# A graph network kernel: the passage from node steps to edge tail reordered

**Trace summary.** The page is one execution under the profiler, slowest core; times in us unless marked ns, Lnnn a source line. Parts: engine busy times, 40 slices in busy tenths (PEclk is TensorE's granted clock), DMA queues, the critical chain, the costliest instruction groups (busy, mean ns, idle before and its releaser), DMA issues.

```text
span 3192.6 us, 54796 instructions
## 1 busy us (share of the span) xinstructions
PE 3089.7 (97%) x14711; PEld 2567.1 (80%) x14711; DVE 2010.9 (63%) x4460; ACT 2145.7 (67%) x3830; POOL 1454.2 (46%) x1294
## 2 busy tenths in 40 slices
PE   2899999999999999999999999999999999996998
PEld 2788888888888888888888888888888888885998
DVE  4556666666666666666666666666666666655997
ACT  3677777777777777777777777777777777653443
POOL 4334444444444444444444444444444444324776
PEclk9999999999999999999999999999999999998999
DMA  4234433344334443344333443334433333327896
GB/s 142 48 87 117 121 104 106 112 121 120 99 104 119 121 117 98 107 121 121 111 101 110 121 121 105 103 113 121 120 100 104 110 112 107 81 82 239 267 265 192
DMA packets 389766, 388.76 MB, mean 122 GB/s; under 512 B 31434, under 2 KB 283360, under 8 KB 389690
## 3 DMA queue, kind: packets, MB, share of 16 engines
q1 hardware_dynamic: 347076, 305.95, 31.9%
q0 software_dynamic: 39200, 76.39, 9.6%
q10 hardware_dynamic: 3414, 5.58, 0.5%
HBM read 189.31 MB, written 199.20 MB: 122 GB/s over the span
## 4 chain that ended last, share of the span: by engine, by line
PE 95%; issue 1%; DMA 1%; POOL 1%; ACTq 0%; ACT 0%; SPq 0%; DVE 0%; POOLq 0%; DVEq 0%
PE bank L1307 33%; PE bank L1297 33%; PE bank L1239 12%; PE bank L1316 8%; PE bank L556 3%; PE bank L546 1%; PE bank L1281 1%; PE bank L1324 1%; DMA own<-in_x,dst_all 0%; PE bank L1267 0%; DMA agg_table<-e_sum,rep_all 0%; DMA own_table<-own 0%; ACTq L829 0%; DMA nat_i<-in_src 0%; PE bank L1266 0%
## 5 line engine op out<-in xcount | busy, mean ns | idle before, releaser
L784 POOL TENSOR_TENSOR h_lo<-h,h_hi 128x512 fp32r<-128x512 f32 x392 | 506.4, 1292 | 1493.8 <-ACT h_hi L927 1493.8
L1297 PE MATMUL bank<-a_hi,w_lo 128*128 128x512 f32 x1568 | 617.5, 394 | 0.0
L1297 PE MATMUL bank<-a_hi,w_hi 128*128 128x512 f32 x1568 | 616.3, 393 | 0.7 <-DVE h L1169 0.7
L1307 PE MATMUL bank<-h_hi,w_lo 128*128 128x512 f32 x1568 | 616.0, 393 | 0.0
L1307 PE MATMUL bank<-h_hi,w_hi 128*128 128x512 f32 x1568 | 613.5, 391 | 0.0
L1297 PE MATMUL bank<-a_lo,w_hi 128*128 128x512 f32 x1568 | 613.1, 391 | 0.0
L1307 PE MATMUL bank<-h_lo,w_hi 128*128 128x512 f32 x1568 | 611.4, 390 | 0.0
L922 ACT ACTIVATE ex<-ex 128x512 f32<-128x512 f32 x392 | 247.8, 632 | 337.6 <-DVE ex L1162 337.6
L927 ACT ACTIVATE h_hi<-h 128x512 fp32r<-128x512 f32 x392 | 247.8, 632 | 298.9 <-DVE h L1169 298.9
L1162 DVE TENSOR_SCALAR ex<-bank 128x512 f32<-128x512 f32 x392 | 270.3, 689 | 212.0 <-ACT bank L917 211.4
L1169 DVE SCALAR_TENSOR_TENSOR h<-ex,bank 128x512 f32<-128x512 f32 x392 | 268.9, 686 | 207.1 <-ACT ex L922 206.2
(11 more groups left out here) (159 smaller groups left out, 5607.1 us busy)
## 6 DMA issues: line engine op xcount, KB each, us to landing
z_table<-z_out SPq DMA_DIRECT2D x392, 256.0 KB, 5.0
own_table<-own SPq DMA_DIRECT2D x98, 320.0 KB, 2.2
x_in<-in_x SPq DMA_DIRECT2D x98, 256.0 KB, 5.3
agg_in<-agg_table SPq DMA_DIRECT2D x98, 256.0 KB, 3.6
x_res<-in_x SPq DMA_DIRECT2D x98, 256.0 KB, 4.4
out<-x_res SPq DMA_DIRECT2D x98, 256.0 KB, 2.1
z_out<-own_table SPq DMA_DIRECT2D x98, 256.0 KB
agg_table<-zeros SPq DMA_DIRECT2D x88, 256.0 KB
```

The lines of the kernel that those rows point to most:

```text
L784: pool.tensor_tensor(h2_lo[:, q, c, :], h2[:, c % 2, :], h2_hi[:, q, c, :].bitcast(F32), ALU.subtract)\
L1297: last = pe.matmul(Y[c % 2][:, :], W[2][a][:, k * H + c * P:k * H + (c + 1) * P], A1[b][:, q, k, :], start=(k == 0 and m == 0), stop=(k == ...
L1307: last = pe.matmul(Z[c % 2][:, :], W[3][a][:, k * H + c * P:k * H + (c + 1) * P], H2[b][:, q, k, :], start=(k == 0 and m == 0), stop=(k == ...
```

**Starting point.**

- time, median of 3 runs: 3189.68 us (3189.66 to 3191.77)
- profiled execution, own time: 3194.36 us
- its span in the trace: 3192.6 us
- PE busy / PEld / DVE / ACT / POOL: 97% / 80% / 63% / 67% / 46%
- PE's share of the chain that ended last: 95%

**Computes.**

```python
h  = relu(layernorm(x))
h  = h + segment_sum(h[src], dst)
h  = elu(relu(h @ w1 + b1) @ w2 + b2)           # 128 -> 512 -> 512
h2 = h + segment_sum(h[src], dst)
out = relu(h2 @ w3 + b3) @ w4 + b4              # 512 -> 512 -> 128
x + out
```

**Change tried.**

- Layer 3 of the last node tile writes four banks instead of two in turn, so its four products follow each other; layer 4 of the last two tiles comes behind them.
- The z store of the last tile is issued as two transfers from SyncE and two from ScalarE.
- `win_rows` is written in step 5, and the first three rows of the tail are loaded before the last z store.
- The last four destination tiles get a buffer each. Their x gathers go mostly ahead of the tail, their z gathers behind the first four source gathers; their additions and stores go to the tail's steps 12 to 19.
- In a tail step VectorE makes the equality matrices before the low part, not after it.
- The node loop ends two steps earlier, and what these steps did is written out in the order below; the tail's first 23 steps instead of 15 are written out.

```diff
+        def ZB(n, k):
+            return banks[(2, 3, 0, 1)[k]] if isinstance(n, int) and n == T - 1 else Z[k % 2]
...
-            for i in range(LOOP1, T + 2):
+            for i in range(LOOP1, T):
...
-        T_FIRST, T_LOOP0 = -3, 12
+        T_FIRST, T_LOOP0 = -3, 20
...
-        LATE_OWN = {"gather": {0: TE2 - 3, 3: TE2 - 2, 6: TE2 - 1},
-                    "add": {0: TE2 - 4, 2: TE2 - 3, 5: TE2 - 2, 8: TE2 - 1},
-                    "store": {1: TE2 - 4, 3: TE2 - 3, 6: TE2 - 2, 9: TE2 - 1}}
+        LATE = range(TE2 - 4, TE2)
+        LATE_OWN = {"x": {0: [TE2 - 3]}, "z": {0: [TE2 - 4, TE2 - 3], 1: [TE2 - 2], 2: [TE2 - 1]},
+                    "add": {12: TE2 - 4, 14: TE2 - 3, 16: TE2 - 2, 18: TE2 - 1},
+                    "store": {13: TE2 - 4, 15: TE2 - 3, 17: TE2 - 2, 19: TE2 - 1}}
+        late_own = [own[:, 0, :], own[:, 1, :], h0[:, :, :].rearrange("p q f -> p (q f)")[:, 0:W],
+                    agg_in[:, :, :].rearrange("p q f -> p (q f)")[:, 0:W]]
...
+        def store_z_parts(engine, n, q, parts):
+            engine.wait_ge(z_flipped, KC * (n + 1))
+            if isinstance(n, int) and n == T - 1:
+                engine.wait_ge(z_stored[1 - q], z_filled(T - 2, 1 - q))
+            base = N - ROWS if isinstance(n, int) and n == T - 1 else n * ROWS
+            for f in parts:
+                rows = z_table[bass.ds(base, ROWS), f * P:(f + 1) * P]
+                engine.dma_start(rows.rearrange("(g b j) c -> b j g c", b=Q, j=SUB),
+                                 z_out[f * Q:(f + 1) * Q, q, :].rearrange("b (j g c) -> b j g c", j=SUB, g=4))\
+                      .then_inc(z_stored[q], 16)
...
-            sp.wait_ge(window_ready, 1)
-            sp.dma_start(win_rows.rearrange("(t c) -> t c", c=P), nat[0:TE4, 4, :]).then_inc(rows_stored, 16)
-            sp.wait_ge(rows_stored, 32)
...
+            def late_store(e, q):
+                sp.wait_ge(own_added, e + 1)
+                sp.dma_start(own_table[bass.ds(e * P, P), :], late_own[e - LATE[0]]).then_inc(late_stored[e - LATE[0]], 16)
...
         def tail_pool(...):
             def step(s, r, summed, rows, chained):
-                if s in LATE_OWN["gather"] and not chained:
-                    own_gather(LATE_OWN["gather"][s], LATE_OWN["gather"][s] % 2)
                 e, r3 = s + 3, (r + 3) % 4
                 if t_exists(e):
                     wait(pool, t_lo, e - 3)
                     pool.indirect_dma_start(g_in[r3], None, summed,
...
+                if not chained:
+                    for part in ("x", "z"):
+                        for late in LATE_OWN[part].get(s, []):
+                            late_gather(late, part)
...
         def tail_dve(...):
+            def late_add(e, q):
+                j = e - LATE[0]
+                dve.wait_ge(late_got[j], 32)
+                dve.tensor_tensor(late_own[j], late_own[j], b34_row[:, :], ALU.add).then_inc(own_added, 1)
...
                 if t_exists(s):
-                    dve.wait_ge(t_hi, s + 1)
-                    dve.tensor_tensor(g_lo[r], g_in[r], g_hi[r].bitcast(F32), ALU.subtract).then_inc(t_lo, 1)
                     dve.wait_ge(t_row[r], filled4(s, r))
                     wait(dve, t_sum_ps, s - 3)
...
                     last.then_inc(t_eq, 1)
+                    dve.wait_ge(t_hi, s + 1)
+                    dve.tensor_tensor(g_lo[r], g_in[r], g_hi[r].bitcast(F32), ALU.subtract).then_inc(t_lo, 1)
...
             node_loop(sp, step)
-            tail_sync(sp, own_store)
+            store_z(T - 2, T % 2)
+            load_res(T - 2, T % 2)
+            load_res(T - 1, 1 - T % 2)
+            own_part(sp, general_case, own_store, T - 6, T % 2)
+            sp.wait_ge(rows_stored, 32)
+            sp.wait_ge(e_compared, TE2)
+            with sp.If(general_case < 1):
+                for e in range(3):
+                    window_row(e, e)
+            store_z(T - 1, 1 - T % 2, parts=(0, 1))
+            store_out(T - 2, T % 2)
+            own_part(sp, general_case, own_store, T - 5, 1 - T % 2)
+            store_out(T - 1, 1 - T % 2)
+            tail_sync(sp, own_store, window_row)
...
+            def late_gather(e, part):
+                j = e - LATE[0]
+                if j < 2 and part == "x":
+                    pool.wait_ge(own_stored[e % 2], filled(e, e % 2) - 16)
+                if j >= 2 and part == "x":
+                    pool.wait_ge(hT_ps, T)
+                rows, table = (late_own[j][:, 0:H], z_table) if part == "z" else (late_own[j][:, H:W], x)
+                pool.indirect_dma_start(rows, None, table, bass.IndirectOffsetOnAxis(ap=dst_all[:, e:e + 1], axis=0))\
+                    .then_inc(late_got[j], 16)
...
-                for i in range(FIRST, T + 2):
+                for i in range(FIRST, T + 1):
                     step(i, i % 2, True)
+                for e in LATE:
+                    if e not in LATE_OWN["x"][0]:
+                        late_gather(e, "x")
...
             node_loop(act, step)
+            relu_3(T - 2, 3)
+            upper_3(T - 2, 3)
+            relu_3(T - 1, 0)
+            upper_3(T - 1, 0)
+            relu_3(T - 1, 1)
+            store_z_parts(act, T - 1, (T - 1) % 2, (2, 3))
+            bias_4(T - 2)
+            upper_3(T - 1, 1)
+            relu_3(T - 1, 2)
+            upper_3(T - 1, 2)
+            relu_3(T - 1, 3)
+            upper_3(T - 1, 3)
+            bias_4(T - 1)
...
             node_loop(dve, step)
+            flip_z(T - 2, 3, T % 2)
+            low_3(T - 2, 3)
+            own_part(dve, general_case, own_add, T - 6, T % 2)
+            for k in range(KC):
+                flip_z(T - 1, k, 1 - T % 2)
+            low_3(T - 1, 0)
+            add_res(T - 2, T % 2)
+            for k in range(1, KC):
+                low_3(T - 1, k)
+            own_part(dve, general_case, own_add, T - 5, 1 - T % 2)
+            add_res(T - 1, 1 - T % 2)
...
             node_loop(pe, step)
+            for c in range(KC):
+                layer3(T - 1, c, 1 - T % 2)
+            layer4(T - 2, 3)
+            transpose_out(T - 2, T)
+            for k in range(KC):
+                layer4(T - 1, k)
+            transpose_out(T - 1, T)
```

More of the change, by code:

```diff
@@ L212, in gnn_kernel @@
         own_stored = [sem(f"own_stored{q}") for q in range(2)]
+        late_got = [sem(f"late_got{j}") for j in range(4)]
+        late_stored = [sem(f"late_stored{j}") for j in range(4)]
         t_row = [sem(f"t_row{r}") for r in range(4)]
@@ L350, in gnn_kernel, with tail_sync @@
         CHAIN_END = 16 * TE2
-        def tail_sync(sp, own_store):
+        def store_z_parts(engine, n, q, parts):
[8 more added lines that the diff above has]
+                      .then_inc(z_stored[q], 16)
+        def tail_sync(sp, own_store, window_row):
             general_case = is_general(sp)
@@ L368, in tail_sync, with own_wait @@
                 sp.wait_ge(c_done, CHAIN_END)
-            sp.wait_ge(window_ready, 1)
-            sp.dma_start(win_rows.rearrange("(t c) -> t c", c=P), nat[0:TE4, 4, :]).then_inc(rows_stored, 16)
-            sp.wait_ge(rows_stored, 32)
             sp.wait_ge(z_stored[(T - 1) % 2], z_filled(T - 1, (T - 1) % 2))
+            def late_store(e, q):
+                sp.wait_ge(own_added, e + 1)
+                sp.dma_start(own_table[bass.ds(e * P, P), :], late_own[e - LATE[0]]).then_inc(late_stored[e - LATE[0]], 16)
+            def own_wait(e, q):
+                sp.wait_ge(late_stored[e - LATE[0]], 16)
             def step(s, r):
                 if isinstance(s, int) and s in LATE_OWN["store"]:
-                    own_part(sp, general_case, own_store, LATE_OWN["store"][s], LATE_OWN["store"][s] % 2)
+                    own_part(sp, general_case, late_store, LATE_OWN["store"][s], 0)
                 e, r2 = s + 2, (r + 2) % 4
-                if t_exists(e):
+                if isinstance(e, int) and 0 <= e < 3:
+                    with sp.If(general_case > 0):
+                        window_row(e, r2)
+                elif t_exists(e):
                     wait(sp, t_eq, e - 3)
-                    sp.dma_start(e_row[:, r2, :], win_rows[None, bass.ds(e * P, P)].broadcast_to([P, P]))\
-                      .then_inc(t_row[r2], 16)
+                    window_row(e, r2)
                 e = s
@@ L384, in step @@
                     wait(sp, t_pre, e - 3)
-                    sp.wait_ge(own_stored[r % 2], filled(e, r % 2))
+                    if isinstance(e, int) and e in LATE:
+                        own_part(sp, general_case, own_wait, e, 0)
+                        with sp.If(general_case > 0):
+                            sp.wait_ge(own_stored[r % 2], filled(e, r % 2))
+                    else:
+                        sp.wait_ge(own_stored[r % 2], filled(e, r % 2))
                     sp.dma_start(f_z[r], own_table[bass.ds(e * P, P), 0:H]).then_inc(t_z[r], 16)
@@ L392, in tail_sync, with tail_pool @@
             quad_loop(sp, step)
-        def tail_pool(pool, own_gather, general_case):
```

(35 more changed lines are left out.)

**Effect.** Change in run time: -0.19%.

The kernel after takes 3184.89 us (median of 14 runs, 3181.75 to 3186.61), the kernel before 3189.98 us (14 runs, 3188.34 to 3193.63): a ratio of 0.9981, 95% interval 0.9973 to 0.9989. It is faster by 5.1 us by the medians and by some 6 us by the ratio (3.5 to 8.6), where 15 us were predicted. The time lies above the predicted range, and 0.19% is the outcome "within 0.2%", to which the prediction gave 0.08.

The account below looks back on a forecast made before the run. A passage of waits between two TensorE-paced stretches sets the end, passing gains one to one. 9.6 us at the first source gather, 2 and 5.19 behind: about 17, less 2, leaves 15: 3174.5 us, 8 in 10 between 3167 and 3182.

Parts of the forecast that it names:

- layer 3 in four banks: Last node tile's layer 3: no wait for two banks to empty, so the last transposition comes about 4.5 us earlier.
- second queue for the z store: Last z store: two queues halve the 3.86 us in which its four stores are issued, saving 1.9 us.
- destination gathers out of the way of the first source gather: Between z's landing and the first source gather: destination gathers go ahead of it or behind, saving 3.2 us.
- waits behind the first source gather: Start of the tail: about 2 us of the 2.74 us row wait and VectorE's 5.19 us at a late gather go.
- given back in the tail: Steady tail: four late additions of 0.82 us, their stores and late gathers between source gathers cost 2 us.
- The rival that the prediction named: Passage and tail: colliding DMA lands everything later, eating the gain, about 3192 us; within 0.2% 0.08, slower 0.04.

**Why the prediction was wrong: right way, three times too large.**

**The main cause of the gain is the last layer 3 in four banks.** With that part alone put back into two banks, and the order of work around it, the kernel took 3192.76 us (ratio to before 1.0008, interval 0.9999 to 1.0017), against 3184.89 us with it (0.9981, 0.9973 to 0.9989). The whole gain hangs on it: without it all other parts of the change together are not measurably faster than the kernel before. The prediction sized this term at 4.5 us, from three moved layer-4 groups of 0.69 us and a 2.39 us stall. In the trace z is complete 5.2 us earlier. That step was right.

The other terms were wrong, all in the same direction. The traces give (us; the waits behind the first source gather, and with them the sum, against a second trace of the kernel before):

| step | predicted | measured |
|---|---|---|
| layer 3 in four banks | 4.5 | 5.2 |
| second queue for the z store | 1.9 | 0.4 |
| destination gathers out of the way of the first source gather | 3.2 | -0.2 |
| waits behind the first source gather | 7.2 | 3.0 |
| given back in the tail | -2 | -3.9 |
| sum | 14.8 | 4.5 |

**The second queue was put at 1.9 us, half of the 3.86 us of issues; 0.4 us came.** From the first issue to the landing it takes 7.7 us in before and 7.3 in after; with the store of after issued from one queue again it took 8.1. The prediction took issue time for landing time: the transfer of 1 MB with its landing goes on behind the last issue in both. The time with one queue was 3187.88 us, 3.0 us over that of after, with intervals that overlap a little; how much of that the queue is stays open.

**Moving the destination gathers was put at 3.2 us; nothing came.** Between the landing of z and the first source gather there were 3.25 us before, filled by two gathers and a gap of 1.03 us, and there are 3.43 us after, of which 3.30 us are empty. In both kernels GpSimd waits for z in front of its branch into the tail's code. In before two gathers stood between the landing and the branch, and most of what the branch costs passed while they ran; in after nothing stands there. With the wait moved behind the branch, the gather started 0.8 us after the landing. So 5.4 us, not 9.6, were gained at the first source gather.

**The waits behind it were put at 7 us; 3.0 came.** They were 2 us of waiting for the tail's rows and 5.19 us in which VectorE stood at a late destination gather. Two things were wrong. First, the 5.19 us were read from one slow execution. A second trace of the unchanged kernel has the same wait at 1.93 us and a passage 5.2 us shorter: the gather landed after 5.96 us instead of 7.92, TensorE had stood for 1.79 us instead of 5.71 and came back at 2.4 GHz instead of 1.2. The profiled execution took 3194.36 us where the three runs then known had a median of 3189.68. The prediction had both numbers before it and did not ask what in the trace was the excess. Against the first trace the passage gained 13.6 us, against the second only 8.4. Second, the savings were added as if the waits followed each other. In both traces of before the chain that ended last goes from the z stores through SyncE's next transfers (in the first a load of 4.46 us, the store of the rows of 3.69, the store of a destination tile of 5.44) to the late gather, beside the landing of z and the source gathers. With the first way shortened, the second sets the end: in after the chain goes through the landing of z and through source gathers of 7.33 and 5.85 us. That fits the run in two banks, where the rows and the late gathers were out of the way and z came as late as in before, and nothing was gained. The rows and the gathers were not tested one by one.

**The tail gave back 3.9 us; 2 us were allowed, for another reason.** The prediction took the tail for paced by TensorE, which is busy 10.00 of 10 us there, so that the gain of the passage reaches the end one to one but for the four late additions and their stores. In the trace of after the steps in which these run keep 2.68 us; ten later ones are late. There an output buffer takes 11.0 us from one addition to the next on it, four tiles later, where TensorE needs 10.72: GpSimd comes to the scatter 6.4 us behind the addition, and 4.6 us more pass to the next addition. GpSimd is behind from the start, since the passage brought TensorE's work forward by more than the gathers (tile 4's transposition by 13.6 us, tile 8's gather by 5.4, against the first trace of before; 8.4 and 6.3 against the second), and a gather and a scatter hold it for 0.97 and 1.02 us with 0.30 us behind each: 2.59 us of 2.68, so it catches up by 0.09 us a tile at best.

Being behind was not enough: in the second trace of before GpSimd is 6.2 us behind, and no step is late. The change also made the low part, which releases the next gather, the last operation of VectorE's step; the prediction passed over that line of the diff. With that order alone undone, no tile behind the 16th is late, the tail gives back 1.3 us instead of 3.9, and the median is 3181.86 us, 3.0 us lower, though the intervals overlap. With that order alone put into the kernel before, no tile is late in the one trace, where GpSimd is only 4.8 us behind; its time, 3193.69 us, is 3.1 us over that of before, with an interval that holds 1. In the traces more than two late steps came only where GpSimd was far behind and the order was the new one. By which wait the order delays TensorE then was not settled: the traces show the additions and the gathers late together.

In sum: 8.4 us of passage, as the second trace has it, less 3.9 us given back in the tail, are 4.5 us; 5.1 were measured.

**The rival that the prediction named was in part right.** It was that the DMA engines eat the gain when everything lands earlier. With the 3.30 us hole removed, the first source gather started 2.5 us earlier and the median moved by only 1.0 us, within the spread. In the trace the gather of tile 5 landed only 0.9 us earlier and TensorE's clock fell to 1.2 GHz; but the DMA share, 1.05 and 1.04 for 10 us, was 1.04 and 1.02 in after too, and the trace is of the slowest execution of that kernel. That the DMA engines ate this gain is not shown. In the change as it was made, the gain of the four banks was not eaten.

**What to carry to other kernels.**

Before a saving is read from a trace, compare the profiled execution's own time with the median, and look for what it holds above it: here one late gather and the lower clock behind it were worth 5 us, as much as the whole change brought. Before savings are added, see whether their waits lie on one chain or side by side: of waits side by side only the longer counts. Here a wait in front of a branch left the branch's 3.30 us open, and the same wait behind the branch hid them, although the time did not follow. Where an engine beside the pacing one has only some hundredths of a microsecond of slack per step, a lead lost at the start is not won back, and then even the order of two operations on a third engine can cost the pace.

**What the runs showed of the hardware that was not expected.**

- GpSimd's branch into the tail cost 3.30 us with nothing running between the wait and it, and 1.03 us were left of it behind two gathers; the trace has an instruction transfer of 8 KB within that time.
- The same gather, at the same place of the same kernel, landed after 5.96 and 7.92 us in two runs; with the lower granted clock behind the longer one, the passage was 5.2 us longer.
